# Reordering the opening of attention, the scatter and load queues, and the last stage's GpSimd work in a fused attention and mixture-of-experts kernel

### Which function is being tuned?

```python
xn = _layernorm(x)                                   # x: 16 x 256 x 256, float32
q, k, v = xn @ Wq + bq, xn @ Wk + bk, xn @ Wv + bv   # 16 heads of 16
att = softmax(einsum(q, k) / sqrt(16))
s = einsum(att, v) + xn
logits = xn @ router_w.T                             # top 1 of 8 experts, sigmoid of its logit
routed = sum over experts of (silu(gate) * up) @ down of (xn * score)
shared = silu(xn @ shared_gate) * (xn @ shared_up) @ shared_down
out = x + s * silu(shared + routed)
```

### Which lines change?

In the opening, the scores of unit 0 are computed within `logits(3)`, in two PSUM banks of their own (those of the projections and of the transposes), and their maxima are taken between the reads of the logits; the scores of unit 1 are spread over the routing's steps. `routed`, which releases GpSimd's scatter, is set once the destinations are there; the routing tables are made in five pieces after VectorE's steps 0 to 4 and release their readers with `tabled`. In SyncE's queue the early load for the scatter comes first in its step, and two waits for the scatter ask for smaller counts. On GpSimd the fill of free rows comes one quarter turn later, and in the shared pairs `sx` of a pair comes behind `o1` and `ob` of the pair before it.

```diff
@@ -199,6 +199,7 @@
 
         PROJ, ST, PV, TRN = 3, 4, 6, 7
         LT = (2, PV)
+        EARLY = (PROJ, TRN)
         SC = 8
 
 
...
@@ -395,21 +396,21 @@
 
             def step(i, w):
                 m, b = w % 2, i * (RING // 2) + w // 2
+                if isinstance(i, int) and i == 0 and w in (1, 3):
+                    sp.wait_ge(xr_ready, 4 if w == 1 else 12)
+                    load_early(w // 2 + 1)
                 if m == 1 and not (isinstance(i, int) and RING * i + w == 1):
                     sp.wait_ge(normed, count(i, w, 1, -1))
                     store_s(b - 1)
                 if m == 0 and exists(i, w, 8):
                     sp.wait_ge(xt_ready, b + 3)
                     if not (isinstance(b, int) and b < 1):
-                        sp.wait_ge(xr_ready, b * 4 + 12)
+                        sp.wait_ge(xr_ready, {1: 8, 2: 16}[b] if isinstance(b, int) and b < 3 else b * 4 + 12)
                     rows(b + 4, w // 2 % 2, xst, xst_in)
                 if exists(i, w, 1):
                     max_rows(i, w + 1)
                 if exists(i, w, AHEAD - 1):
                     pack(i, w + AHEAD - 1)
-                if isinstance(i, int) and i == 0 and w in (1, 3):
-                    sp.wait_ge(xr_ready, 4 if w == 1 else 12)
-                    load_early(w // 2 + 1)
 
             def store_s(b):
                 sp.dma_start(s_d[bass.ds(b * N, N), :].rearrange("(j p) c -> p j c", p=P), sst[:, :, :])\
@@ -589,8 +590,10 @@
                         pool.wait_ge(half_in, n * 32 + 32)
                     if w % 2 == 1 and loads:
                         split_part(n, w % 4 // 2, n * 2 + (w % 4 // 2 + 1))
-                    if w % 4 == 3 and not (isinstance(n, int) and n == PADS):
-                        fill_free_rows(n)
+                    if opening and w == 7:
+                        pool.wait_ge(tabled, 1)
+                    if w % 4 == 3 and not (opening and w == 3):
+                        fill_free_rows(i * (RING // 4) + (w // 4 - 1))
             pairs(pool, body)
 
 
@@ -624,9 +627,6 @@
                         g.indirect_dma_start(out=rb[:, p, j, :], out_offset=None, in_=ys_d,
                                              in_offset=bass.IndirectOffsetOnAxis(ap=idx3[:, p, j:j + 1], axis=0))\
                          .then_inc(r_in[p], 16)
-                if now:
-                    pool.wait_ge(fin_in[p], h * 48 + 48)
-                    g.tensor_tensor(sx[:, p, :, :], sl[:, p, :, :], nl[:, p, :, :], ALU.add).then_inc(s_added, 1)
                 if last:
                     pool.wait_ge(z_silu, b)
                     pool.wait_ge(s_added, b)
@@ -634,6 +634,9 @@
                     pool.wait_ge(gated, b)
                     wait(pool, o_out[p1], h1 * 16)
                     g.tensor_tensor(ob[:, p1, :, :], o1[:, p1, :, :], xl[:, p1, :, :], ALU.add).then_inc(o_done, 1)
+                if now:
+                    pool.wait_ge(fin_in[p], h * 48 + 48)
+                    g.tensor_tensor(sx[:, p, :, :], sl[:, p, :, :], nl[:, p, :, :], ALU.add).then_inc(s_added, 1)
             pair.engine = pool
             shared_pairs(pair)
 
@@ -907,38 +910,46 @@
...
-                chain(v.tensor_copy(dest[:, :], destf[:, :]))
-            def route_tables():
+                v.tensor_copy(dest[:, :], destf[:, :]).then_inc(routed, 1)
+            def free_places():
...
                 chain(v.tensor_tensor_scan(free[:, :], ones[:, 0:E], cnt[:, :], 0.0, ALU.mult, ALU.add))
...
+            def free_rows():
...
+            def slot_experts():
...
+            def slot_halves():
...
+            def slot_counts():
...
-                v.tensor_copy(slots_by[0:1, :], tend[0:1, :]).then_inc(routed, 1)
+                v.tensor_copy(slots_by[0:1, :], tend[0:1, :]).then_inc(tabled, 1)
...
@@ -965,6 +976,12 @@
                 j, hp = c // 4, c % 4
                 dve.wait_ge(s_ready, count(i, w, SC, c + 1))
                 v.reduce_max(mx[:, w % 2, 2 * hp:2 * hp + 2, j], SA[c % 3], AX.X).then_inc(s_reduced, 1)
+
+            def reduce_early(c):
+                j, hp = c // 4, c % 4
+                dve.wait_ge(s_ready, c + 1)
+                v.reduce_max(mx[:, 0, 2 * hp:2 * hp + 2, j], ps[:, EARLY[c % 2], :].rearrange("p (h k) -> p h k", k=N), AX.X)\
+                 .then_inc(s_reduced, 1)
 
             def max_lo(i, w):
                 dve.wait_ge(m_hi, count(i, w, 1, 1))
@@ -1010,26 +1027,32 @@
             v.tensor_copy(steps[:, :, :], steps_i[:, :, :])
             v.tensor_copy(slot_f[:, :, :], slot_i[:, :, :])
             v.tensor_copy(pad_f[:, :, :], pad_i[:, :, :])
+            reduce_early(0)
+            reduce_early(1)
             take_logits(6)
+            for c in range(2, 6):
+                reduce_early(c)
             take_logits(7)
+            reduce_early(6)
+            reduce_early(7)
             lo_parts(0, 2)
             route_top1()
+            max_lo(0, 0)
             dve.wait_ge(pads_set, RING // 2 + 1)
             v_copy(1, 0, 0)
-            for c in range(SC):
-                if c == SC // 2:
-                    v_copy(2, 0, 1)
-                reduce_chunk(0, 0, c)
-            max_lo(0, 0)
             route_counts()
+            v_copy(2, 0, 1)
+            for c in range(3):
+                reduce_chunk(0, 1, c)
             lo_parts(0, 3)
             xt_rest(2, 0)
             route_slots()
+            for c in range(3, 6):
+                reduce_chunk(0, 1, c)
+            lo_parts(0, 4)
             route_rows()
-            lo_parts(0, 4)
-            for c in range(SC):
+            for c in range(6, SC):
                 reduce_chunk(0, 1, c)
-            route_tables()
 
             def step(i, w):
                 first = isinstance(i, int) and RING * i + w == 0
@@ -1059,6 +1082,18 @@
             def body(i):
                 for w in range(RING):
                     step(i, w)
+                    if isinstance(i, int) and i == 0:
+
+                        if w == 0:
+                            free_places()
+                        if w == 1:
+                            free_rows()
+                        if w == 2:
+                            slot_experts()
+                        if w == 3:
+                            slot_halves()
+                        if w == 4:
+                            slot_counts()
             pairs(dve, body)
             norm(TURNS, -1)
 
@@ -1158,14 +1193,23 @@
                     pe.wait_ge(lt_copied, i * 2 + n + 1)
                     wait(pe, lg_copied, i * 2 + (n - 1))
                     transpose(ps[:, LT[n], 0:P], lT[:, n, :]).then_inc(lg_ready, 1)
+
+                def scores_within(c):
+                    if i == TT // GT - 1:
+                        scores_early(c)
+                        scores_early(c + 1)
                 for j in range(6):
                     tr(j)
+                scores_within(0)
                 group(0)
                 tr(6)
                 tr(7)
                 by_token(0)
+                scores_within(2)
                 group(1)
+                scores_within(4)
                 by_token(1)
+                scores_within(6)
 
             def xt(b, par, nth):
 
@@ -1206,6 +1250,21 @@
                     return mmul(SA[c % 3][:, h, :], q[:, col + j * P:col + (j + 1) * P], k[:, col:col + N],
                                 start=True, stop=True, tile_position=(HALF * (s // 2 % 2), 0))
                 return head
+
+            def scores_early(c):
+
+                j, hp = c // 4, c % 4
+                if c == 0:
+                    pe.wait_ge(qk_lo, 2)
+                    pe.wait_ge(xt_lo, 2)
+                    pe.wait_ge(packed[0], 96)
+                wait(pe, s_reduced, c - 1)
+                q, k = place(QP, 0, 0, MROW), place(KP, 0, 0, MROW)
+                for h in range(2):
+                    col = (2 * hp + h) * N
+                    ins = mmul(ps[:, EARLY[c % 2], h * N:(h + 1) * N], q[:, col + j * P:col + (j + 1) * P],
+                               k[:, col:col + N], start=True, stop=True, tile_position=(0, 0))
+                ins.then_inc(s_ready, 1)
 
             def scores_alone(i, w, c):
                 head = scores(i, w, c)
@@ -1277,14 +1336,12 @@
             pe.wait_ge(qk_lo, 1)
             qk(1, 0)
             logits(3)
-            pe.wait_ge(qk_lo, 2)
-            pe.wait_ge(xt_lo, 2)
+            pe.wait_ge(s_reduced, SC - 1)
             qk(2, 1)
             pe.wait_ge(lg_copied, TT // 4)
+            max_t(0, 0)
             pe.wait_ge(qk_lo, 3)
             v_tile(0, 0)
-            for c in range(3):
-                scores_alone(0, 0, c)
 
             pe.wait_ge(oh_ready, 1)
             hot = oh[:, :, :].rearrange("p t e -> p (t e)")
@@ -1292,17 +1349,18 @@
             mmul(ps[:, ST + 1, 0:TT * E], ones[:, :], hot, start=True, stop=True).then_inc(rank_ready, 1)
             pe.wait_ge(v_copied, 1)
             v_tile(0, 1)
-            for c in range(3, SC):
```

(13 more changed lines are left out.)

### What did one profiled run look like?

The page is one execution under the profiler, slowest core; times in us unless marked ns, Lnnn a source line. Parts: engine busy times, 40 slices in busy tenths (PEclk is TensorE's granted clock), DMA queues, the critical chain, the costliest instruction groups (busy, mean ns, idle before and its releaser), DMA issues.

```text
span 750.4 us, 17259 instructions
## 1 busy us (share of the span) xinstructions
PE 667.5 (89%) x5438; PEld 545.1 (73%) x5439; DVE 437.2 (58%) x933; ACT 329.5 (44%) x693; POOL 297.1 (40%) x330
## 2 busy tenths in 40 slices
PE   0778596999999999998999999999999998888992
PEld 0456474767777767665578888888889998888991
DVE  6765975888888888886034444444444444443431
ACT  1341264767777777766533332233333333332331
POOL 8000055444361727000002566666002565556664
PEclk9775588999999999999589999999999999999997
DMA  8463465777676868541026243441113444553443
GB/s 273 154 175 66 85 172 130 191 155 181 150 187 141 199 151 186 131 120 27 30 81 215 61 133 133 134 140 56 56 49 103 145 129 134 156 167 126 150 131 99
DMA packets 90236, 99.45 MB, mean 133 GB/s; under 512 B 9712, under 2 KB 84336, under 8 KB 90192
## 3 DMA queue, kind: packets, MB, share of 16 engines
q1 hardware_dynamic: 83200, 76.98, 38.9%
q0 software_dynamic: 6992, 21.90, 9.2%
HBM read 50.34 MB, written 22.81 MB: 97 GB/s over the span
## 4 chain that ended last, share of the span: by engine, by line
PE 61%; issue 13%; POOL 10%; DVE 7%; DMA 3%; SPq 3%; ACT 2%; POOLq 0%; DVEq 0%; ACTq 0%
PE ps L1389 22%; PE ps L1230 10%; PE ps L1137 9%; PE ps L1254 7%; PE ps L1184 6%; PE ps L1191 3%; POOL rb L624 3%; POOL o L633 3%; POOL sx L629 2%; SPq L360 2%; DVE mx L967 2%; PE ps L1416 2%; DMA xa<-xn_d 1%; DMA s_d<-sst 1%; PE ps L1153 1%
## 5 line engine op out<-in xcount | busy, mean ns | idle before, releaser
L967 DVE TENSOR_REDUCE mx<-ps 128x2 f32<-128x512 f32 x256 | 164.6, 678 | 38.9 <-PE ps L1206 38.5
L1230 PE MATMUL ps<-QP,KP 50*128 50x256 f32 x512 | 104.5, 324 | 9.7 <-DMA QP<-mm 5.5
L1230 PEld LDWEIGHTS ps<-QP,KP 50*128 50x128 f32 x512 | 74.8, 197 | 43.5 <-issue 14.7
L1206 PE MATMUL ps<-KP,QP 48*128 48x256 f32 x512 | 104.3, 324 | 2.2 <-DVE mx L967 2.0
L1389 PE MATMUL ps<-WHI,xTf 128*128 x312 | 101.8, 408 | 0.6 <-ACT xTf L756 0.6
L1416 PE MATMUL ps<-xT,SHI 128*128 128x256 f32 x512 | 89.2, 287 | 0.9 <-ACT xT L777 0.8
L718 ACT ACTIVATE PT<-ps 128x512 f32<-128x512 f32 x128 | 69.6, 595 | 31.0 <-PE ps L1230 30.8
L718 ACT ACTIVATE late<-ps 128x512 f32<-128x512 f32 x128 | 72.3, 588 | 20.0 <-PE ps L1230 20.0
L534 POOL DMA_DIRECT2D WRAW<-in_wgu x16 | 9.1, 567 | 180.5 <-PE ps L1389 122.7
L1206 PEld LDWEIGHTS ps<-KP,QP 48*128 48x128 f32 x512 | 74.6, 196 | 4.0 <-DVE mx L967 3.2
L1416 PEld LDWEIGHTS ps<-xT,SHI 128*128 128x128 f32 x512 | 74.5, 196 | 1.3 <-issue 1.0
(11 more groups left out here) (164 smaller groups left out, 1324.5 us busy)
## 6 DMA issues: line engine op xcount, KB each, us to landing
QP<-stag SPq DMA_DIRECT2D x96, 128.0 KB, 3.5
KP<-stag SPq DMA_DIRECT2D x96, 128.0 KB, 4.1
WRAW<-in_wgu POOLq DMA_DIRECT2D x16, 512.0 KB, 4.9
xin<-xs_d SPq DMA_DIRECT2D x39, 128.0 KB, 2.1
ys_d<-yb SPq DMA_DIRECT2D x39, 128.0 KB, 1.7
x_all<-in_x SPq DMA_DIRECT2D x4, 1024.0 KB, 9.5
xn_d<-xnr SPq DMA_DIRECT2D x8, 512.0 KB, 2.9
late<-xn_d SPq DMA_DIRECT2D x16, 256.0 KB, 3.4
```

The lines of the kernel that those rows point to most:

```text
L967: v.reduce_max(mx[:, w % 2, 2 * hp:2 * hp + 2, j], SA[c % 3], AX.X).then_inc(s_reduced, 1)
L1206: return mmul(SA[c % 3][:, h, :], q[:, col + j * P:col + (j + 1) * P], k[:, col:col + N], start=True, stop=True, tile_position=(HALF * (s ...
L1230: return mmul(ps[:, ST + c % 2, h * N:(h + 1) * N], k[:, col + kt * P:col + (kt + 1) * P], q[:, col:col + N], start=True, stop=True, tile_ ...
```

### What were the times without the change?

| what | value |
|---|---|
| time, median of 3 runs | 759.06 us (753.37 to 762.98) |
| time of the profiled execution | 751.95 us |
| its span | 750.4 us |
| TensorE (matmul) busy | 667.5 us, 89% |
| VectorE busy | 437.2 us, 58% |
| ScalarE busy | 329.5 us, 44% |
| GpSimd busy | 297.1 us, 40% |
| mean granted TensorE clock, as a share of full speed | 0.929 |

### What did the forecast say?

The prediction took TensorE to bound the kernel wherever it is not stalled. Its terms, 1 + 3 + 6 + 8 + 2 = 20 us, led from 759 to 739 us, with 729 to 751 in 8 cases of 10.

### What happened to the run time?

Faster: a run takes 4.0% less time than it did.

The kernel takes 723.39 us (median of 4 runs, 722.3 to 730.0) against 756.21 us before (median of 4, too): the ratio is 0.960, with a 95% interval of 0.951 to 0.970. Some executions of a kernel run slower than its others, and ratios here are taken from the faster ones alone, so they need not equal the quotient of the medians beside them. The span of the profiled execution fell from 750.4 to 720.7 us, by 29.7 us. Both spans can be cut at the same places of the program. A step of attention is cut where its projection of q and k starts on TensorE (step 0 at 99.16 us before, at 96.04 after); a shared pair is cut where its first down projection starts.

A forecast was written before the change was run, and what follows sets the result against it.

The forecast's parts named there:

- three places that I named: Where TensorE stalls: the opening, SyncE's queue with its waits for the scatter, and the shared pairs.
- the routed experts: The stretch of the routed experts: it should not change.
- the shared pairs at 8 us: Shared pairs: with sx last the loop opens, giving back 8 of TensorE's 12.8 us of waiting for rows.
- The end, put at 2 us: Kernel's end: one sx less between last loads and last output, and its gather starts sooner, 2 us gained.
- SyncE's queue at 6 us: SyncE's waits for the scatter: TensorE's 5.5 us stall from 115 to 124 us vanishes, plus about 1 us clock.
- The tables at 3 us: Opening, 88 to 97 us: tables leave the path of unit 2's maxima, so about 3 us come back.
- the early scores at 1 us: Before step 0: unit 0's eight reductions move into VectorE's slack, much is given back, 1 us gained.
- five small pieces fit into VectorE's idle time: Tables: five small pieces fit into VectorE's idle time of later steps, so about 3 us come back.
- The other side: Early scores delay routing 6 us, pieces delay units 2 to 6, loads pile up: 763 us; slower 0.03.

### Why was the prediction too small?

I forecast 739 us with a range of 729 to 751; the kernel takes 723.4. The direction was right, and two of the three places that I named gave the gain: SyncE's queue in attention and the shared pairs. The opening gave none that can be told. The sum, 20 us, was too small in both places that counted. As forecast, the stretch that holds the routed experts hardly changed (423.29 and 422.65 us).

**The main cause of the measured gain.** One GpSimd addition, `sx`, stood ahead of the two operations `o1` and `ob` of the pair before, whose end releases the next loads, and `sx` itself waited for such loads, 35.8 us in all. With it there, 13 shared pairs took 135.88 us; with it last, and nothing else changed, they took 119.66 us, the end came 3.8 us sooner as well, and the kernel fell to 734.9 us from 755.0. The second part is SyncE's queue in attention: its new order, with the smaller wait counts, alone brought 741.4 us from 755.0. With both orders and the old opening and tables the kernel took 722.8 us, the whole change beside it 721.9.

**The step that failed: the shared pairs at 8 us.** The prediction counted 8 of TensorE's 12.8 us of waiting, "because the loads still follow ob". They do still follow it, but that costs next to nothing once `ob` follows TensorE. Before, the loop from one `ob` through the loads and `sx` to the next took 10.7 us a pair and, but for one wait of 3.6 us, waited for no result of TensorE; TensorE's work on a pair takes 9.1 to 9.2. With `sx` of the next pair ahead of it, each `ob` waited for loads that the `ob` just before it had released. Afterwards an `ob` needs only loads released two pairs earlier, and this way round no longer sets the pace: `ob` came every 9.21 us. So all of the excess went: 16.1 us in 13 pairs. Of it, 11.9 us are idle time of TensorE (12.8 to 0.9) and 4.2 us are the same 992 matmuls done faster, 123.05 to 118.87 us, at a granted clock of 1.00 instead of 0.97. I had left that second part out. The end, put at 2 us, brought 3.7.

That the loop was the cause, and not the place of the load that TensorE waited for, was tested apart: with only that load, of TensorE's next input rows, moved one turn earlier in SyncE's queue, TensorE ran nine pairs at 9.08 us and then fell to 10.85, while GpSimd's `ob` kept its 10.6 us. From the first of the 13 pairs to the end of the kernel 3.7 us were gained, not 20.

**SyncE's queue at 6 us.** The mechanism was right: the load for the scatter stood behind the packing, the row maxima behind the wait, and the stall is gone. The size was low. The queue's edit alone shortened attention's steps 0 to 6 from 59.66 to 50.49 us, by 9.2. I had read the idle time of one window of 9 us (5.5 us), added 1 us for the clock, and put the 6.5 into the sum as 6. The stalled step itself took 16.60 us where the same step takes 8.68 without the stall: 7.9 us. The idle time in it was right, 5.5 us (5.71 against 0.21); the term that was too small is the clock, 2.4 us instead of 1, as the same 94 matmuls kept TensorE busy for 10.89 us at a mean granted clock of 0.79 and for 8.47 us at 1.00. A later step, 9.47 us before, gained 1.2 us more, and I had not counted it.

**The tables at 3 us and the early scores at 1 us.** Making the routing tables in five pieces took the wait at step 0 away, as forecast: TensorE is busy 8.74 of 9 us there, 5.73 before. But "five small pieces fit into VectorE's idle time" failed. Behind step 2 a piece met GpSimd's splitting of weights, TensorE waited 1.2 us for VectorE's row maxima, its granted clock over the step was 0.85, and the step took 11.66 us, where it takes 8.68 at 1.00 in the kernel with the queue's edit alone. So in the whole change steps 0 to 6 took 53.58 us, 3.1 us more than with the queue's edit alone. The tables in pieces by themselves gave a ratio of 1.001 (0.995 to 1.007). No run has the early scores alone; together with the pieces they bring nothing that can be measured over the two orders without them (0.957 against 0.955).

**The other side.** I had named one way to a slower kernel: the early scores hold TensorE up, and routing starts 6 us later. In the first profile of the whole change the next projection did start 4.4 us later (62.49 us against 58.08), in the second it did not (57.93 us), and step 0 was not later in either (96.04 and 89.96 us against 99.16).

### What carries over to other kernels?

Where stages repeat, take the cost of a stall from the length of the repeated step against its undisturbed length (here 16.6 against 8.7 us for a step of attention, and 135.88 / 13 = 10.45 against 119.76 / 13 = 9.21 us for a shared pair), not from the idle time of a window alone: the length holds the slower clock too. Where an engine waits for a load, follow what releases the load round to itself; if that closes a loop that does not pass through the waiting engine and is longer than that engine's own work, its length is the pace. Here opening it gave back everything down to TensorE's pace, while moving the load alone only let TensorE run ahead until the lead was used up. On an engine that works in order, put what nobody waits for behind what releases others.

### What did the runs show of the hardware?

A short VectorE operation on operands in SBUF can take several times as long beside a GpSimd operation, and end just after it. The piece of the tables behind step 2, in the timeline of the kernel after:

```profile
113.97 0.83 POOL L542 CAST WHI<-WRAW 128x768 fp32r<-128x768 f32 x1
114.17 0.67 DVE L932 TENSOR_TENSOR pad_s<-pad_s,pad_f 128x7 f32<-128x7 f32 x1
...
114.95 0.48 DVE L934 TENSOR_TENSOR slot_f<-slot_f,tend 128x320 f32<-128x320 f32 x1
114.99 2.12 POOL L545 TENSOR_TENSOR WLO<-WRAW,WHI 128x768 fp32r<-128x768 f32 x1 [0.19 <-POOL WHI L542]
115.46 0.48 DVE L936 TENSOR_REDUCE eidf<-slot_f 128x40 f32<-128x320 f32 x1
115.98 1.17 DVE L937 TENSOR_SCALAR eidf<-eidf 128x40 f32<-128x40 f32 x1
117.19 0.69 DVE L978 TENSOR_REDUCE mx<-ps 128x2 f32<-128x512 f32 x1
```

The same operations in the kernel before, with GpSimd idle:

```profile
89.41 0.17 DVE L925 TENSOR_TENSOR pad_s<-pad_s,pad_f 128x7 f32<-128x7 f32 x1
...
90.22 0.48 DVE L930 TENSOR_REDUCE eidf<-slot_f 128x40 f32<-128x320 f32 x1
90.74 0.18 DVE L931 TENSOR_SCALAR eidf<-eidf 128x40 f32<-128x40 f32 x1
```

The addition took 0.67 us instead of 0.17 and ended at 114.84 us, just after GpSimd's cast (114.80); the minimum took 1.17 instead of 0.18 and ended at 117.15, just after GpSimd's subtraction (117.11). The reduction between them took 0.48 us both times. In the second profile of the whole change the two operations took 0.69 and 1.17 us again. With the tables in pieces and nothing else changed, GpSimd split no weights at that time, and they took 0.16 and 0.18 us in the same place. The Trainium skill, "SBUF — State Buffer", section "Who interferes with whom", says that VectorE and GpSimd share a pair of SBUF ports, that a VectorE instruction with two inputs in SBUF contends there with a GpSimd instruction that reads SBUF, that in VectorE's two-port performance modes, which `tensor_scalar` can enter, whoever issues first holds the pair for the whole instruction, and that `tensor_reduce` never contends. The trace agrees so far: each of the two slow operations started after the GpSimd operation and ended 0.04 us behind it, and the reduction kept its 0.48 us; the ports themselves it does not show. The five small operations of this piece took 1.5 us in the kernel before (89.41 to 90.92) and 3.0 us beside GpSimd's splitting (114.17 to 117.15).

TensorE's clock took part in both stalls: the granted clock was 0.79 over the stalled step of attention, in which TensorE stood idle for 5.71 us, and 1.00 over the same step without the stall, where 1.00 is the 2.4 GHz level and 0.50 the 1.2 GHz one. In the 13 shared pairs it was 0.97 with 12.8 us of idle time and 1.00 with 0.9. The Trainium skill, "Perfetto Trace Analysis", section "Matmul Optimizations", asks for matmuls back to back because the engine scales its power with its use; the 4.2 us that the same 992 matmuls gained in the shared pairs, once they stood closer together, agree with it.
